# Sixteen-head attention with heads of 8: order of the softmax halves, a banded value matrix, and 32 gather buffers

## The diff under test

In both attentions with heads of 8, DVE does both softmax halves of a batch before it adds the projection of an earlier batch; PE transposes X and makes the query of batch t + 2 after the transposes of the probabilities, and ACT's copies follow the same order. The value matrix is built as a band: each chunk touches at most 4 heads, so POOL writes 4 blocks of 9 columns in place of 8, into rings that are zeroed once. In layer 3 each gathered tile has a buffer of its own (32), so a gather no longer waits for a combine, and the first softmax comes after four combines and one norm of two batches; the norm of batches 2 and 3, and the combines and the norm of batches 4 to 7, stand behind the softmaxes of turns 0 and 1.

```diff
+NEAR = 4
+VSTEP = VW + VB
+VRING = (CHUNKS - 1) * VSTEP - (PER_HALF - 1) * VB + VW
...
+        vbd = [R1[:, 34 * 512 + i * VRING:34 * 512 + (i + 1) * VRING] for i in range(VBD_RING)]
+        got3 = [R1[:, i * P:(i + 1) * P] for i in range(2 * NB)]
+
+        def vbd_chunk(b, ch):
+            at = ch * VSTEP - ch % PER_HALF * VB
+            return vbd[b % VBD_RING][:, at:at + VW]
+
+        def vbd_near(ring):
+
+            assert CHUNKS * VSTEP <= VRING + (NEAR + 1) * VB
+            return bass.AP(vbd[ring].tensor, vbd[ring].offset, [vbd[ring].ap[0], [VSTEP, CHUNKS], [VB, NEAR], [1, VB]])
...
                 def values(b):
                     if b >= VBD_RING:
                         pool.wait_ge(n_o, B + b - VBD_RING + 1)
-                    g.tensor_tensor(vbd[b % VBD_RING][:, :, :, 0:8],
-                                    spread(v_rows[:, :, b, :].rearrange("p c (o e) -> p c o e", o=1), 2, HEADS),
+                    g.tensor_tensor(vbd_near(b % VBD_RING)[:, :, :, 0:8],
+                                    spread(v_rows[:, :, b, :].rearrange("p c (o e) -> p c o e", o=1), 2, NEAR),
                                     spread(rowmask[:, :, :].rearrange("p c (j o) -> p c j o", o=1), 3, 8),
                                     ALU.mult).then_inc(n_vbd, 1)
+                if L.nar_n == 0:
+                    pool.wait_ge(s_psum, 2 * UNITS)
+                    c.link(g.memset(R1[:, 34 * 512:34 * 512 + VBD_RING * VRING], 0.0))
...
-                for b in range(4):
-                    keys(b)
+                keys(0)
+                keys(1)
                 if R is not None:
                     gather(R, 1)
...
+                keys(2)
+                keys(3)
...
+                    if R.n == 1:
+                        if n >= 16:
+                            pool.wait_ge(combined, COMBINE0[1] + n - 15)
+                        g.indirect_dma_start(got3[n], None, R.outs[0:R.total, :],
+                                             bass.IndirectOffsetOnAxis(ap=from_row[k][:, t:t + 1], axis=0)).then_inc(gathered3[n % 16], 16)
+                        continue
...
@@ PE, the loop over t @@
                     if t > 0:
                         turn_back(t - 1)
-                    if t + 2 < NB:
-                        turn_x(t + 2)
                     if t + 1 < NB:
                         scores(t + 1)
-                    if t + 2 < NB:
-                        query(t + 2)
                     if t < NB:
                         turn_p(t, 1)
                         turn_p(t, 2)
+                    if t + 2 < NB:
+                        turn_x(t + 2)
+                        query(t + 2)
                     if t > 0:
                         turn_o(t - 1)
...
@@ ACT, the loop over t @@
                     if t < NB:
                         turned_p(t, 0)
+                    if t < NB:
+                        exps(t, 1)
+                        turned_p(t, 1)
+                        turned_p(t, 2)
                     if t + 2 < NB:
                         turned_x(t + 2)
-                    if t < NB:
-                        exps(t, 1)
-                    if t + 2 < NB:
                         query(t + 2)
-                    if t < NB:
-                        turned_p(t, 1)
-                        turned_p(t, 2)
...
@@ DVE @@
-                    for b0, nb in NORM_GROUPS[2:]:
+                    for i in range(2):
+                        combine(i)
+                    norm_group(0, 2, n_xn)
+                    for i in range(2, 4):
+                        combine(i)
+                    todo = {0: [(norm_group, (2, 2, n_xn)), (combine, (4,)), (combine, (5,))],
+                            1: [(combine, (6,)), (combine, (7,)), (norm_group, (4, 4, n_xn))]}
+                    for b0, nb in NORM_GROUPS[3:]:
...
-                    for b0, nb in NORM_GROUPS[:2]:
-                        for i in range(nb):
-                            combine(b0 + i)
-                        norm_group(b0, nb, n_xn)
-                for t in range(-2, NB + 1):
-                    if 0 <= t < NB:
+                for t in range(NB + 1):
+                    if t < NB:
                         softmax(t, 0)
+                        softmax(t, 1)
                     if t >= 2:
                         add_y(t - 2)
-                    if 0 <= t < NB:
-                        softmax(t, 1)
                     if t > 0:
                         normalise(t - 1)
```

More of the change, by code:

```diff
@@ L193, in build @@
         slotmask = sb("slotmask", [P, 4])
-        rowmask = sb("rowmask", [P, CHUNKS, HEADS])
+        rowmask = sb("rowmask", [P, CHUNKS, NEAR])
         v_rows = sb("v_rows", [P, CHUNKS, NB, 8])
@@ L285, in build @@
         OSn = [RH[0:VW, 2048 + i * 256:2048 + (i + 1) * 256] for i in range(2)]
-        vbd = [R1[:, 34 * 512 + i * CHUNKS * VW:34 * 512 + (i + 1) * CHUNKS * VW]
-               .rearrange("p (c j x) -> p c j x", c=CHUNKS, j=HEADS) for i in range(VBD_RING)]
+        vbd = [R1[:, 34 * 512 + i * VRING:34 * 512 + (i + 1) * VRING] for i in range(VBD_RING)]
[6 more added lines that the diff above has]
+            return bass.AP(vbd[ring].tensor, vbd[ring].offset, [vbd[ring].ap[0], [VSTEP, CHUNKS], [VB, NEAR], [1, VB]])
         rows0 = RA[:, 0:CAP_ROWS].rearrange("p (t d) -> p t d", d=D)
@@ L368, in build @@
         gathered = [sem(f"gathered{i}") for i in range(4)]
+        gathered3 = [sem(f"gathered3_{i}") for i in range(16)]
         combined = sem("combined")
@@ L627, in _ @@
             for i in range(CHUNKS):
-                at = CHUNK_AT[i] - i // PER_HALF * HALF
+                at = CHUNK_AT[i] - i // PER_HALF * HALF - i % PER_HALF * NK
                 c.link(g.affine_select(out=rowmask[:, i, :], in_=rowmask[:, i, :], compare_op=ALU.is_ge, fill=0.0,
-                                       base=at, pattern=[[-NK, HEADS]], channel_multiplier=1))
+                                       base=at, pattern=[[-NK, NEAR]], channel_multiplier=1))
                 c.link(g.affine_select(out=rowmask[:, i, :], in_=rowmask[:, i, :], compare_op=ALU.is_ge, fill=0.0,
-                                       base=NK - 1 - at, pattern=[[NK, HEADS]], channel_multiplier=-1))
+                                       base=NK - 1 - at, pattern=[[NK, NEAR]], channel_multiplier=-1))
             for i in (PER_HALF - 1, CHUNKS - 1):
                 c.link(g.affine_select(out=rowmask[:, i, :], in_=rowmask[:, i, :], compare_op=ALU.is_ge, fill=0.0,
-                                       base=HALF - PER_HALF * P, pattern=[[0, HEADS]], channel_multiplier=1))
+                                       base=HALF - PER_HALF * P, pattern=[[0, NEAR]], channel_multiplier=1))
                 c.link(g.memset(v_rows[:, i, :, :], 0.0))
@@ L704, in values @@
                         pool.wait_ge(n_o, B + b - VBD_RING + 1)
-                    g.tensor_tensor(vbd[b % VBD_RING][:, :, :, 0:8],
-                                    spread(v_rows[:, :, b, :].rearrange("p c (o e) -> p c o e", o=1), 2, HEADS),
+                    g.tensor_tensor(vbd_near(b % VBD_RING)[:, :, :, 0:8],
+                                    spread(v_rows[:, :, b, :].rearrange("p c (o e) -> p c o e", o=1), 2, NEAR),
                                     spread(rowmask[:, :, :].rearrange("p c (j o) -> p c j o", o=1), 3, 8),
                                     ALU.mult).then_inc(n_vbd, 1)
+                if L.nar_n == 0:
+                    pool.wait_ge(s_psum, 2 * UNITS)
+                    c.link(g.memset(R1[:, 34 * 512:34 * 512 + VBD_RING * VRING], 0.0))
+                    for ring in range(VBD_RING):
+                        g.tensor_copy(vbd_near(ring)[:, :, :, 8:9], rowmask[:, :, :].rearrange("p c (j o) -> p c j o", o=1))
                 pool.wait_ge(emptied, STAGE_END[f"kv{L.n}"])
@@ L1001, in weigh @@
                         last = mm(bank[7][0:VW, half * P:(half + 1) * P],
-                                  vbd[b % VBD_RING][:, ch, :, :].rearrange("p j x -> p (j x)"), PTn[g][:, i * P:(i + 1) * P],
+                                  vbd_chunk(b, ch), PTn[g][:, i * P:(i + 1) * P],
                                   start=(ch % PER_HALF == 0), stop=(ch % PER_HALF == PER_HALF - 1))
@@ L1739, in combine @@
                     for k in range(2):
-                        j = 2 * (b % 2) + k
-                        dve.wait_ge(gathered[j], 16 * (COMBINE0[R.n] // 4 + b // 2 + 1))
+                        j = 2 * b + k
+                        dve.wait_ge(gathered3[j % 16], 16 * (j // 16 + 1))
                         xb = X[:, b * D:(b + 1) * D]
-                        stt(xb, got[j][:, :], rc[f"gate{k + 1}"][:, b:b + 1], xb, ALU.mult, ALU.add).then_inc(combined, 1)
+                        stt(xb, got3[j], rc[f"gate{k + 1}"][:, b:b + 1], xb, ALU.mult, ALU.add).then_inc(combined, 1)
                         dve.wait_ge(combined, COMBINE0[R.n] + 2 * b + k + 1)
@@ L2032, in combine_last @@
                     s = t % 4
```

(2 more changed lines are left out.)

## The program it belongs to

```python
# attention of layers 2 and 3 (counted from 0), heads of 8
att = softmax(einsum('blhd,bmhd->blmh', q, k) * 8 ** -0.5, axis=2)
out = einsum('blmh,bmhd->blhd', att, v).reshape(b, l, d)
x = x + out @ Wo            # layer 2 also has a bias; layer 3 a mask on the keys
# feed-forward of layer 2: one shared expert, and 2 of 8 by routing
x = x + shared(norm(x)) + gate1 * expert[i1](norm(x)) + gate2 * expert[i2](norm(x))
```

## Baseline

| | before |
|---|---|
| median of 3 runs | 1308.67 us |
| lowest and highest run | 1305.22 and 1310.48 us |
| profiled execution, its own time | 1304.95 us |
| span of its trace | 1303.3 us |
| PE, DVE, ACT, POOL busy | 79%, 48%, 41%, 24% of the span |
| granted PE clock, mean | 0.888 |

### One profiled run, no edit

The page is one execution under the profiler, slowest core; times in us unless marked ns, Lnnn a source line. Parts: engine busy times, 40 slices in busy tenths (PEclk is TensorE's granted clock), DMA queues, the critical chain, the costliest instruction groups (busy, mean ns, idle before and its releaser), DMA issues.

```text
span 1303.3 us, 21070 instructions
## 1 busy us (share of the span) xinstructions
PE 1028.2 (79%) x6433; PEld 781.7 (60%) x6434; DVE 628.4 (48%) x2057; ACT 530.2 (41%) x1154; POOL 307.5 (24%) x440
## 2 busy tenths in 40 slices
PE   7899999993969999998768873859993566867880
PEld 4588888751756888885456663536662455754540
DVE  1266766640015776765676650313335655655342
ACT  5655555552434555554136642413321233532220
POOL 5000000036143112000133300451116433102225
PEclk9999999986887999999879986779996678986896
DMA  8200000202331000001000002511111000000112
GB/s 242 81 2 0 0 0 0 62 19 68 112 100 32 9 10 12 2 1 33 0 2 1 1 3 83 174 50 47 48 43 34 17 9 17 1 1 17 49 49 72
DMA packets 47031, 48.93 MB, mean 38 GB/s; under 512 B 8824, under 2 KB 36732, under 8 KB 46972
## 3 DMA queue, kind: packets, MB, share of 16 engines
q1 hardware_dynamic: 36227, 25.75, 6.8%
q0 software_dynamic: 9104, 21.25, 5.2%
q10 hardware_dynamic: 1640, 1.16, 0.3%
HBM read 29.83 MB, written 17.04 MB: 36 GB/s over the span
## 4 chain that ended last, share of the span: by engine, by line
PE 65%; DVE 12%; POOL 9%; issue 6%; DMA 4%; ACT 2%; ACTq 1%; POOLq 0%; DVEq 0%; SPq 0%
PE psum L879 8%; POOL rows L737 6%; PE psum L860 5%; PE psum L1139 5%; PE psum L868 5%; PE psum L1001 5%; PE psum L852 4%; PE psum L887 4%; PE psum L1156 3%; PE psum L833 3%; PE psum L990 2%; PE psum L922 2%; POOL got L751 2%; DVE RA L1754 2%; DVE mx L1752 2%
## 5 line engine op out<-in xcount | busy, mean ns | idle before, releaser
L1350 ACT ACTIVATE RA<-psum 128x256 f32<-128x256 f32 (+2 forms) x272 | 134.3, 495 | 151.9 <-PE psum L868 74.4
L737 POOL DMA_INDIRECT rows<-XN,to_row x80 | 77.9, 974 | 220.6 <-DVE texp L2008 197.1
L879 PE MATMUL psum<-RV,RA 77*128 77x65 f32 x1024 | 129.5, 269 | 0.3 <-DVE RA L1860 0.3
L879 PEld LDWEIGHTS psum<-RV,RA 77*128 77x128 f32 x1024 | 125.4, 193 | 0.6 <-issue 0.6
L1848 DVE TENSOR_REDUCE mx<-psum 128x4 f32<-128x308 f32 x128 | 60.9, 476 | 104.5 <-PE psum L860 103.0
L751 POOL DMA_INDIRECT got<-outs,from_row x80 | 77.3, 967 | 121.6 <-DVE X L2025 98.4
L860 PE MATMUL psum<-R,xnT 128*128 (+1 forms) x256 | 91.3, 440 | 0.0
L1350 ACT ACTIVATE RH<-psum 128x512 f32<-128x512 f32 (+4 forms) x164 | 67.1, 450 | 58.8 <-PE psum L1001 37.3
L2080 DVE COPY RH<-psum 128x512 f32<-128x512 f32 (+1 forms) x62 | 37.0, 597 | 108.5 <-PE psum L1147 108.4
L990 PE MATMUL psum<-ident,RA 128*128 128x128 f32 x320 | 52.6, 302 | 45.4 <-ACT RA L1439 45.4
L1001 PE MATMUL psum<-RH,R 128*72 128x128 f32 x640 | 87.5, 289 | 0.0
(11 more groups left out here) (274 smaller groups left out, 1942.8 us busy)
## 6 DMA issues: line engine op xcount, KB each, us to landing
RW<-in_L_ffn_w_dram SPq DMA_DIRECT2D x16, 256.0 KB, 2.9
R<-in_L_ffn_experts_w_dram SPq DMA_DIRECT2D x16, 256.0 KB, 3.1
outs<-row_out POOLq DMA_DIRECT2D x62, 64.0 KB, 1.8
rows<-zero_tile POOLq DMA_DIRECT2D x1, 2560.0 KB, 19.1
R<-in_L_ffn_Wl_ND2H_dram SPq DMA_DIRECT2D x1, 2048.0 KB, 9.7
row_in<-rows SPq DMA_DIRECT2D x32, 64.0 KB, 1.8
RV<-rows SPq DMA_DIRECT2D x30, 64.0 KB, 1.8
rows<-zero_tile POOLq DMA_DIRECT2D x1, 1408.0 KB, 22.2
```

Source lines behind the costliest of these rows:

```text
L737: g.indirect_dma_start(R.rows[:, :], bass.IndirectOffsetOnAxis(ap=to_row[k][:, t:t + 1], axis=0), XN[:, t * D:(t + 1) * D], None).then_inc ...
L879: last = mm(O_BANK[:, i * OB:(i + 1) * OB], PT[u % 2][:, i, :], vw[s][:, h, :], start=True, stop=True)
L1350: return a(o, i, ACT.Copy)
```

## On the chip

The kernel now needs 1.1% more time.

The changed kernel takes 1323.26 us (median of 4 runs, 1317.38 to 1327.38) against 1308.54 us before (median of 4 runs): ratio 1.0112, 95% interval 1.0067 to 1.0157. It is slower. The profiled execution has a span of 1322.9 us, 19.6 more than before.

A forecast was written before the change was run, and what follows sets the result against it. The prediction took layer 2's chain through DVE and PE to open, but PE's new waits for ACT's copies to set the pitch. Layer 2 +13, layer 3's second half +4, its start -10: +7 us, 1315 us, range 1294 to 1329.

The forecast's parts named there:

- the sum: Whole kernel: +13 us in layer 2, +4 in layer 3's second half, -10 at layer 3's start, together +7 us.
- The wait that should go: Layer 2's attention: PE's wait for DVE before the scores, 13.5 us over 16 batches, should go.
- The wait that should come: Layer 2's attention: PE stands through ACT's copies of X and the query, 2 us a batch, pitch near 7.0 us.
- The size of layer 2's loss: Layer 2's attention: about 14 turns losing 0.9 us each, 13 us lost.
- Layer 3's gain: Layer 3's attention: first softmax some 12 us sooner, 8 to 11 us kept; 3 to 5 lost in the second half.
- The holes: Layer 3's attention: holes before the combines of turns 3 and 7 stay, shorter by half of the value product.

## Looking back

### Why the prediction was right

The prediction took the slowdown for likeliest: +13 us in layer 2's attention and -6 in layer 3's, 1315 us in all, range 1294 to 1329. Measured were 1323.26 us. The mechanism was right, the new waits on PE; parts of the sum agree by luck, as said below.

The main cause of the slowdown is the new order of PE and ACT in the loop over batches: PE turns X, makes the query from it and then turns the output in direct succession, and each step waits for an ACT copy of the one before (the query reads the copy of X; the turned output is written over the query, so it waits until that is copied). With that order alone put back, and the rest of the change kept, the kernel took 1276.44 us in place of 1323.26; with that order alone put into the kernel before, it took 1361.18 us in place of 1306.29.

- **The wait that should go.** The prediction said that PE's wait for DVE ahead of the scores, 13.5 us over layer 2's 16 batches, would go once both softmax halves stood ahead of the output addition. It went: 0.0 us after the change. With the old order of PE and ACT this opens the loop altogether: a turn of layer 2 then takes 5.35 us instead of 6.45, and PE is busy 53.7 of 54 us (690 to 744 us of its span).
- **The wait that should come.** It forecast about 2 us of PE waiting in each turn of layer 2, and a turn near 7.0 us. Measured: 11.7 us before the query and 7.1 before the output's transpose over the layer, beside 6.1 behind the exponential: 1.6 us a turn, of which 1.2 are the two new waits, and a turn of 7.27 us. The chain gives the reason: the copy of X (0.18 us of it on the chain) stands in ACT's order behind two copies of the probabilities (0.87 us), these behind the exponential (0.61) and one more copy (0.60); PE can go on only when the last of them is done.
- **The size of layer 2's loss.** 13 us were forecast, as about 14 turns that lose 0.9 us each; 17.0 were measured. Both turns had been taken some 0.3 us too short. The one before the change was put at 6.1 us, layer 3's 6.88 less the 0.80 of the mask's matmuls, and is 6.45: in layer 3 the scores behind the mask take only 0.52 us, in layer 2 without it 0.80. The one after was put at 7.0 and is 7.27. That the loss of a turn still comes out near, at 0.82 us, is luck. By the weighings in the chain, the twelve full turns lost 9.9 us of the 17.0. Two terms were not in the sum. The first turn, from the first softmax to the second batch's weighing, lost 4.0 us (16.8 in place of 12.8; the granted clock stood at 0.50 up to about 676 us of the span, before the change up to about 671). And three later weighings took 3.36, 3.41 and 3.43 us in place of 1.76 while the clock fell, 4.9 us together. The last turns, which have no new X and query, gained 1.9. The first of the slow weighings in the chain:

```profile
710.45 3.36 PE psum L1023 x16
```

- **Layer 3's gain.** 10 us kept at the start and 4 lost later were forecast, 6 in all; it is 5.0. The first softmax came 16.6 us after the first gather instead of 30.9, so 14.4 sooner (12 forecast). Own buffers have no part in that: with four gather buffers in place of 32 it came 16.5 us after. At the ninth softmax 5.8 of it was left (108.7 us instead of 114.5), less than the 8 to 11 forecast. With the old order of PE and ACT 10.3 was left (104.2 us), so about 4.5 of the 8.6 lost on the way are the new order's, and the other 4 fall to the rest, the moved norms among it. From the ninth softmax to the end it lost 0.8 us (65.5 instead of 64.7), not 4. With the old order that stretch took 56.0 us, so the new order cost 9.5 there, and DVE's order and the rest gave 8.7 back: a turn grew from 6.88 to 7.45 us, but the last norms no longer stand in the chain. So the sum of layer 3 is near because two errors offset each other.
- **The holes.** The prediction kept them, because POOL's gathers stand behind values(b), which waits for PE's weighing. They are there with the same steps: 6.1 us from the end of the weighing to the softmax in the changed kernel, against 6.6 before (1054.04 to 1060.63 us). The 0.5 is the value product, 0.74 us in place of 1.28. A third hole with these steps, ahead of the eighth softmax, stands in the chain before and after the change too (1094.45 to 1100.45 us after); the prediction named only two. With four buffers in place of 32 the stage took 174.2 us as well, so waits for a free buffer were not what set its length.
- **What the sum leaves.** The two stages changed by +17.0 and -5.0, 12.0 in all, where +7 was forecast. The medians differ by 14.7 us, twice the forecast, the two spans by 19.6. Of the 7.6 between 12.0 and 19.6, 4.9 lie in the last feed-forward, whose work the change leaves as it was. In the five kernels, traced once each, it took 136.0, 140.9, 138.6, 139.1 and 138.1 us. Of the 4.9, 2.9 are one group of matmuls behind the final norms, 6.64 us in place of 3.72, with the granted clock at 0.50 throughout (1190 to 1198 us) where before the change it had risen to 1.00 (by 1177 us). The rest was not traced.

On gaps that repeat: the Trainium skill, Perfetto Trace Analysis, section Optimization Strategy, says that the same gap recurring on the engine that should be saturated can mean that SBUF or PSUM has no room for the next tile, as with too few buffers. For PE's recurring holes in the changed kernel's layer 3 the runs do not bear that out: 32 buffers and 4 gave 174.2 us alike, and what stood ahead of the gathers in the holes was the value product and the keys in POOL's order.

What stays open: how the 29.9 us that the change gains without the new order of PE and ACT divide among DVE's order, the band and the new start of layer 3; no kernel with one of these alone was run.

### What to carry to other kernels

When a reorder takes one engine out of a loop's chain, write down the chain that is left, engine by engine in program order, copies included: a step that needs another engine's copy of the step right before it waits, here, for the copy and for all that is queued ahead of the copy. Keep independent work of the first engine between the two: here the scores and the transposes of the probabilities between X's transpose, the query and the output's transpose were worth 46.8 us. Before adding buffers, look whether a wait for a buffer stands in the chain, and what else stands ahead of the transfer in its issuer's order: here 28 more buffers took 4.5 us of waits from POOL and nothing from the time.

### What the hardware showed

Between 680 and 780 us, in layer 2's attention, TensorE's granted clock fell three times after the change, for a few microseconds each. Ahead of the first fall PE had been busy 6.43 of 8 us, then 1.78 of 2, then 0.80 of 2 (columns: stretch, its us, busy us and instructions of PE, PEld, DVE, ACT and POOL, granted PE clock, DMA share, GB/s):

```profile
698.00:706.00 8.00, 6.43 (x53) 5.03 (x51) 4.86 (x12) 4.24 (x10) 2.12 (x4) 1.00 0.00 0
...
708.00:710.00 2.00, 0.80 (x5) 0.37 (x3) 1.95 (x3) 1.40 (x4) 0.00 (x0) 1.00 0.00 0
710.00:712.00 2.00, 1.85 (x10) 1.88 (x11) 0.35 (x1) 0.89 (x3) 0.00 (x0) 0.60 0.03 8
712.00:714.00 2.00, 2.00 (x12) 2.00 (x11) 0.00 (x0) 0.00 (x0) 0.00 (x0) 0.54 0.00 0
```

0.54 lies near the lower of the two levels, 1.2 GHz. Before the change the clock stayed at 1.00 from 680 to 760 us, with PE busy 67.1 of those 80 us, and in the kernel with PE's old order at 1.00 from 690 to 744 us, with 53.7 of 54. The three falls cost 4.9 us of the 17.0. In layer 2's attention they are seen only with the new order, but they do not grow with the waits: in the kernel before with the new order alone, PE was busy 42.1 of the 60 us from 676 to 736 us at a granted clock of 1.00, and the clock fell once in layer 2's attention after its start, to 0.50 from 738 to 742 us. What sets off a fall stays open.
